# Silu on ScalarE in place of Tanh and VectorE's product, and the scan's exponentials in one step

**Trace summary.** The page is one execution under the profiler, slowest core; times in us unless marked ns, Lnnn a source line. Parts: engine busy times, 40 slices in busy tenths (PEclk is TensorE's granted clock), DMA queues, the critical chain, the costliest instruction groups (busy, mean ns, idle before and its releaser), DMA issues.

```text
span 1151.4 us, 20805 instructions
## 1 busy us (share of the span) xinstructions
PE 1019.6 (89%) x6592; PEld 916.4 (80%) x6596; DVE 732.9 (64%) x1145; ACT 514.7 (45%) x986; POOL 692.6 (60%) x539
## 2 busy tenths in 40 slices
PE   6999998889999799989889968799999999999970
PEld 5899998678988688878779857677898888988860
DVE  5744558988758989758898657741544654355416
ACT  5454554345454444443543554244434653456312
POOL 6978767868556878467687555534443335342415
PEclk9999999999999999999999978889999999999995
DMA  5344451211321312312212231000323232232106
GB/s 174 112 151 139 141 191 47 83 47 56 114 81 55 115 51 70 124 48 81 89 51 93 102 137 67 1 1 16 124 82 109 69 114 77 97 94 87 53 20 215
DMA packets 54062, 102.99 MB, mean 89 GB/s; under 512 B 9530, under 2 KB 27500, under 8 KB 51692
## 3 DMA queue, kind: packets, MB, share of 16 engines
q1 hardware_dynamic: 47596, 84.13, 22.8%
q0 software_dynamic: 6400, 17.99, 4.2%
HBM read 80.44 MB, written 23.76 MB: 90 GB/s over the span
## 4 chain that ended last, share of the span: by engine, by line
PE 62%; DVE 12%; issue 12%; POOL 7%; ACT 5%; DMA 2%; DVEq 0%; POOLq 0%; ACTq 0%; SPq 0%
PE y_ps L805 15%; PE proj_ps L618 14%; PE val_ps L630 6%; PE proj_ps L790 6%; PE y_ps L661 6%; PE mixed_ps L652 4%; PE y_ps L806 3%; PE score_ps L642 2%; POOL w_slot L429 2%; POOL sq_sum L503 2%; ACT hid_p L1006 2%; PE mixed_ps L790 2%; PE score_ps L790 2%; DVE new_d L1179 1%; ACT square L903 1%
## 5 line engine op out<-in xcount | busy, mean ns | idle before, releaser
L618 PE MATMUL proj_ps<-x_all,w_slot 128*128 (+1 forms) x1164 | 299.4, 402 | 10.8 <-DVE x_all L1308 9.2
L618 PEld LDWEIGHTS proj_ps<-x_all,w_slot 128*128 128x128 f32 x1164 | 212.0, 191 | 50.3 <-DVE x_all L1308 9.2
L429 POOL TENSOR_TENSOR w_slot<-w_stage,w_slot 128x512 fp32r<-128x512 f32 (+1 forms) x166 | 204.4, 1255 | 3.0 <-ACT w_slot L960 3.0
L805 PEld LDWEIGHTS y_ps<-w_p,hid_p 128*128 128x128 f32 x1344 | 171.3, 199 | 26.8 <-issue 26.8
L805 PE MATMUL y_ps<-w_p,hid_p 128*128 128x256 f32 x1344 | 182.4, 294 | 11.2 <-issue 10.4
L503 POOL TENSOR_TENSOR sq_sum<-sq_sum,square 128x512 f32<-128x512 f32 x64 | 83.5, 1305 | 148.3 <-ACT square L903 146.3
L536 POOL TENSOR_TENSOR w_p<-stage,w_p 128x2048 fp32r<-128x2048 f32 x16 | 74.2, 4640 | 106.7 <-ACT wd_p L1014 99.9
L630 PE MATMUL val_ps<-w_slot,x_st 128*128 128x256 f32 x768 | 106.8, 290 | 19.3 <-DVE v_sb L1099 10.0
L1006 ACT ACTIVATE full<-proj_ps,b_sb 128x320 f32<-128x320 f32 (+1 forms) x80 | 48.0, 600 | 168.0 <-PE proj_ps L790 144.6
L661 PE MATMUL y_ps<-wo,gated 128*128 128x256 f32 (+1 forms) x768 | 108.6, 292 | 14.4 <-POOL gated L506 14.4
L897 ACT ACTIVATE tanh_qk<-proj_ps 128x512 f32<-128x512 f32 x130 | 77.2, 597 | 89.3 <-PE proj_ps L618 89.3
(11 more groups left out here) (199 smaller groups left out, 1701.0 us busy)
## 6 DMA issues: line engine op xcount, KB each, us to landing
w_stage<-in_wp SPq DMA_DIRECT2D x100, 256.0 KB, 3.0
stage<-in_w SPq DMA_DIRECT2D x16, 1024.0 KB, 5.0
w_stage<-in_wp SPq DMA_DIRECT2D x66, 128.0 KB, 2.5
wo_stage<-in_wout SPq DMA_DIRECT2D x33, 256.0 KB, 2.7
slot_rows<-init_row POOLq DMA_DIRECT2D x8, 650.0 KB, 5.7
rows_in<-slot_rows SPq DMA_DIRECT2D x8, 650.0 KB, 4.1
expert_out<-init_row POOLq DMA_DIRECT2D x8, 512.0 KB, 6.1
part<-expert_out SPq DMA_DIRECT2D x8, 512.0 KB, 7.4
```

Of the source, the lines that this page charges most:

```text
L429: g_.tensor_tensor(out=w_slot[1][:, a:b], in0=w_stage[:, a:b], in1=w_slot[0][:, a:b].bitcast(F32), op=ALU.subtract).then_inc(s["w_split"], 1)
L618: m = nc.tensor.matmul(proj_ps[bank][:], w_slot[i][:, a:a + HD], x_all[k][:, c:c + 1, bass.ds(g * GT, GT)].rearrange("p a t -> p (a t)"), ...
L805: nc.tensor.matmul(to, hid[i][:, f, t], w2_p[k][:, f * C:(f + 1) * C], start=(f == i == k == 0), stop=False)
```

**Old kernel.**

- median time of 3 runs: 1156.63 us (1155.77 to 1159.06)
- span of the profiled execution: 1151.4 us
- TensorE, VectorE, ScalarE, GpSimd busy, whole span: 1019.6, 732.9, 514.7, 692.6 us
- the same from 176 to 660 us (groups 1 to 3 with mixing steps): 439.91, 393.46, 218.10, 347.03 of 484 us
- Tanh of q and k, of v (ScalarE, x130, x64): 77.2 us, 38.2 us
- granted clock of TensorE from 176 to 660 us: 0.98

**Computes.**

```python
qkv = silu(einsum('bnf,of->bno', x, w_qkv))            # q, k, v of every head
gate = sigmoid(einsum('bnf,of->bno', x, w_gate))
...                                                     # out = (q k^T * decay) v
out = norm_w * (out * rsqrt(mean(out * out) + EPS))
x = layernorm(x + einsum('bno,fo->bnf', gate * out, w_out))
...
def step(carry, kv_t):                                  # _wkv: k is x, v is ctx
    p, q, o = carry
    no = maximum(o, u + kt);  A = exp(o - no);  E = exp(u + kt - no)
    y = (A * p + E * vt) / (A * q + E)
    no2 = maximum(w + o, kt); A2 = exp(w + o - no2); E2 = exp(kt - no2)
    return (A2 * p + E2 * vt, A2 * q + E2, no2), y
x = layernorm(x + y)
x = layernorm(x + moe(x))                               # 8 experts, 2 per token, and a shared one
```

**Patch.** Queries, keys and values become one `Silu` on ScalarE, from PSUM into the tile that the matmuls read, and that instruction frees the bank; VectorE's `scaled` is gone, and with it the tiles tanh_qk and tanh_v. The mask is a plain product (the 0.125 has nothing left to take back). Gates stay as Tanh, with VectorE's `1 +`. The four large exponentials of the scan, which stood in two steps of ScalarE (at `keep_arg_d` and `new_terms`), are done in one new step, `exps`, between `exp_args_d` and `new_terms`; later steps move on by one place. The decays of heads 2 to 15, made within the first pair, are made before the first queries.

```diff
@@ -58,7 +58,7 @@
 
 
 PLACES = 4
-STEPS = ("ms sum1 stats1 x1 key0 key1 top diff keep_arg exp_args keep_arg_d exp_args_d new_terms num den den_kept "
+STEPS = ("ms sum1 stats1 x1 key0 key1 top diff keep_arg exp_args keep_arg_d exp_args_d exps new_terms num den den_kept "
          "num_kept num_new quot1 quot2 quot3 mix0 mix1 x2 x2T0 x2T1 logits choice places").split()
 AT = {name: n for n, name in enumerate(STEPS)}
 assert len(STEPS) <= PLACES * NP
@@ -196,9 +196,9 @@
             wo_stage = sb("wo_stage", [P, 2, C])
             wo = [sb(f"wo{i}", [P, 2 * 2, C], F32R) for i in range(2)]
             dist, sq_sum = sb("dist", [P, T]), sb("sq_sum", [P, GT])
-            tanh_v, v_sb = sb("tanh_v", [P, GB // 2, 2 * HD]), sb("v_sb", [P, GB, 2 * HD])
-            tanh_qk, tanh_g, q_sb, k_sb, masked, square = (
-                [sb(f"{n}{r}", [P, GT]) for r in range(2)] for n in "tanh_qk tanh_g q_sb k_sb masked square".split())
+            v_sb = sb("v_sb", [P, GB, 2 * HD])
+            tanh_g, q_sb, k_sb, masked, square = (
+                [sb(f"{n}{r}", [P, GT]) for r in range(2)] for n in "tanh_g q_sb k_sb masked square".split())
             gated_full = sb("gated_full", [P, GT])
             gated = [[sb(f"gated{r}{i}", [P, GT], F32R) for i in range(2)] for r in range(2)]
 
...
@@ -892,9 +892,14 @@
 
         @block.scalar
         def _(act):
-            def tanh(n, bank, to, of, done="tanh_done"):
+            def silu(n, bank, to, of):
+
                 act.wait_ge(s[bank + "_done"], ONE + n)
-                nc.scalar.activation(to, of, ACT.Tanh, scale=0.5).then_inc(s[done], 1)
+                nc.scalar.activation(to, of, ACT.Silu).then_inc(s[bank + "_free"], 1)
+
+            def tanh_gate(n, bank, to, of):
+                act.wait_ge(s[bank + "_done"], ONE + n)
+                nc.scalar.activation(to, of, ACT.Tanh, scale=0.5).then_inc(s[bank + "_free"], 1)
 
             def squares(it, r):
                 act.wait_ge(s["mixed_done"], 2 * it + r + 1)
@@ -912,8 +917,9 @@
                             act.wait_ge(s["x2T_st"], ONE + 16 * m)
                             act.wait_ge(s["logit_done"], ONE + m)
                         nc.scalar.copy(key[:, c * GT:(c + 1) * GT], turn_ps[:]).then_inc(s["key_copied"], 1)
-                for n, (when, keep, new) in enumerate(((AT["keep_arg_d"], keep_e, new_e), (AT["new_terms"], keep_d, new_d))):
-                    if at == when:
+                if at == AT["exps"]:
+
+                    for n, (keep, new) in enumerate(((keep_e, new_e), (keep_d, new_d))):
                         act.wait_ge(s["args_done"], 2 * m + n + 1)
                         nc.scalar.activation(keep[:], keep[:], ACT.Exp, scale=-1.0)
                         nc.scalar.activation(new[:], new[:], ACT.Exp).then_inc(s["exps_done"], 1)
@@ -930,25 +936,24 @@
                 it = g * NP + hp
                 def half_values(h):
 
-                    act.wait_ge(s["val_free"], ONE + 2 * it + h)
-                    tanh(2 * it + 1 + h, "val", tanh_v[:], val_ps[:])
+                    silu(2 * it + 1 + h, "val", v_sb[:, h * GB // 2:(h + 1) * GB // 2, :], val_ps[:])
                 half_values(0)
-                tanh(3 * it + 2, "proj0", tanh_g[0][:], proj_ps[0][:], "proj0_free")
+                tanh_gate(3 * it + 2, "proj0", tanh_g[0][:], proj_ps[0][:])
                 mixing(0)
                 half_values(1)
-                tanh(3 * it + 2, "proj1", tanh_qk[1][:], proj_ps[1][:])
-                tanh(3 * it + 3, "proj0", tanh_qk[0][:], proj_ps[0][:])
+                silu(3 * it + 2, "proj1", q_sb[1][:], proj_ps[1][:])
+                silu(3 * it + 3, "proj0", k_sb[1][:], proj_ps[0][:])
                 squares(it, 0)
                 split_lead("g0", it + 2)
                 split_lead("v", it + 2)
                 lead_wo(it + 1)
                 mixing(1)
-                tanh(3 * it + 3, "proj1", tanh_g[1][:], proj_ps[1][:], "proj1_free")
+                tanh_gate(3 * it + 3, "proj1", tanh_g[1][:], proj_ps[1][:])
                 split_lead("qk1", it + 2)
                 split_lead("g1", it + 2)
                 mixing(2)
-                tanh(3 * it + 4, "proj0", tanh_qk[0][:], proj_ps[0][:])
-                tanh(3 * it + 4, "proj1", tanh_qk[1][:], proj_ps[1][:])
+                silu(3 * it + 4, "proj0", q_sb[0][:], proj_ps[0][:])
+                silu(3 * it + 4, "proj1", k_sb[0][:], proj_ps[1][:])
                 squares(it, 1)
                 split_lead("qk0", it + 3)
                 mixing(3)
@@ -977,16 +982,13 @@
 
             act.wait_ge(s["dve_const"], 2)
             decays(range(0, 2))
+            decays(range(2, NH // 2 + 1))
+            decays(range(NH // 2 + 1, NH))
             for j in range(2):
-                tanh(1, f"proj{j}", tanh_qk[j][:], proj_ps[j][:])
+                silu(1, f"proj{j}", [q_sb, k_sb][j][0][:], proj_ps[j][:])
             split_lead("qk0", 2)
             lead_wo(0)
-            def other_decays(place):
-                if place in (1, 2):
-                    middle = NH // 2 + 1
-                    decays(range(2, middle) if place == 1 else range(middle, NH))
-
-            pair(0, 0, other_decays)
+            pair(0, 0, lambda place: None)
             with act.Fori(1, NP) as hp:
                 pair(0, hp, lambda place: None)
             with act.Fori(1, NG) as g:
@@ -1093,18 +1095,12 @@
             chain = Count(dve, s["dve_chain"])
             link = chain.link
 
-            def scaled(n, r, to, ps, done):
-
-                dve.wait_ge(s["tanh_done"], n)
-                v.scalar_tensor_tensor(out=to, in0=r, scalar=1.0, in1=ps, op0=ALU.add, op1=ALU.mult).then_inc(s[done], 1)
-
             def mask(it, hp, r):
                 dve.wait_ge(s["score_done"], 2 * it + r + 1)
 
-                v.scalar_tensor_tensor(
-                    out=masked[r][:].rearrange("p (b t) -> p b t", t=T), in0=score_ps[:].rearrange("p (b t) -> p b t", t=T),
-                    scalar=0.125, in1=decay[:, bass.ds(2 * hp + r, 1), :].to_broadcast([P, GB, T]),
-                    op0=ALU.mult, op1=ALU.mult).then_inc(s["masked_done"], 1)
+                v.tensor_tensor(
+                    masked[r][:].rearrange("p (b t) -> p b t", t=T), score_ps[:].rearrange("p (b t) -> p b t", t=T),
+                    decay[:, bass.ds(2 * hp + r, 1), :].to_broadcast([P, GB, T]), ALU.mult).then_inc(s["masked_done"], 1)
 
             def gate(it, r):
 
@@ -1276,24 +1272,17 @@
 
             def pair(g, hp, mixing, last=False):
                 it = g * NP + hp
-                def half_values(h):
-                    scaled(6 * it + 3 + h, tanh_v[:], v_sb[:, h * GB // 2:(h + 1) * GB // 2, :], val_ps[:], "val_free")
-                half_values(0)
                 mask(it, hp, 0)
                 scale_wo(it + 1, hp + 1)
                 mixing(0)
-                half_values(1)
                 if last:
 
+                    dve.wait_ge(s["val_done"], ONE + 2 * it + 2)
                     stationary((g + 1) % NG)
-                scaled(6 * it + 5, tanh_qk[1][:], q_sb[1][:], proj_ps[1][:], "proj1_free")
-                scaled(6 * it + 6, tanh_qk[0][:], k_sb[1][:], proj_ps[0][:], "proj0_free")
                 gate(it, 0)
                 mixing(1)
                 mask(it, hp, 1)
                 mixing(2)
-                scaled(6 * it + 7, tanh_qk[0][:], q_sb[0][:], proj_ps[0][:], "proj0_free")
-                scaled(6 * it + 8, tanh_qk[1][:], k_sb[0][:], proj_ps[1][:], "proj1_free")
                 gate(it, 1)
                 mixing(3)
 
@@ -1315,9 +1304,6 @@
             v.tensor_scalar(dist[:], dist[:], 0.0, None, ALU.max).then_inc(s["dve_const"], 1)
             dve.wait_ge(s["x_split"], 1)
             stationary(0)
-            for j in range(2):
-                scaled(j + 1, tanh_qk[j][:], [q_sb, k_sb][j][0][:], proj_ps[j][:], f"proj{j}_free")
-
             dve.wait_ge(s["const_ld"], 16 * 4)
             scale_wo(0, 0)
             def other_tokens(place):
```

More of the change, by code:

```diff
@@ L231, in decoder_layer @@
             "wo_scaled wo_lead wo_split gated_split w_lead w_split x_split x_lead proj0_done proj1_done "
-            "proj0_free proj1_free val_done val_free score_done masked_done tanh_done mixed_done square_done "
+            "proj0_free proj1_free val_done val_free score_done masked_done mixed_done square_done "
             "gated_done sq_added sq_zeroed y_done y_evac ms_done ms_evac "
```

**Outcome.** Change in run time: +2.8%.

The kernel after takes 1190.22 us (median of 4 runs, 1189.12 to 1192.98) against 1157.85 us for the kernel before on the same chip: ratio 1.028, 95% interval 1.0257 to 1.0303. It is 2.8% slower.

A forecast was written before the change was run, and what follows sets the result against it. It took TensorE to bound the kernel from 176 to 660 us, waiting mostly for VectorE. Gains of 22 us (14, 5, 3) less costs of 9 (5, 2, 2) made it 13 us faster: 1144 us, range 1128 to 1157.

The forecast's parts named there:

- the sum: Whole kernel: gains of 22 us less costs of 9 us, 13 us faster.
- Gate, mask and mixing steps 2 us earlier, 14 us of waits saved: Pairs from 176 to 660 us: gate no longer behind two VectorE products; 16 TensorE waits for masked and gated shrink two thirds.
- its way to slower: All twelve table loads (15.4 us) land on the path, GpSimd holds the gated tile: about 1166 us; chance of slower 0.12.
- Shorter hand-overs in all pairs, 5 us: ScalarE to the matmuls, all 32 pairs: shorter hand-overs may give 5 us more.
- Four table loads in each group, and the second half of the values held up: Gathered exponentials, three groups: loads of 1.283 us; values held behind two loads and four exponentials, 6.8 us; cost 5 us.
- the small softmax's loads: ScalarE's table loads for the small softmax: a cost of 2 us.
- the 10 us of waits for v_sb would not be won: TensorE's v_sb waits: 3.33 us lost at the gathered place returns as a wait with masked, 1 to 2 us longer.
- The decays ahead of the first queries, 2 us: Kernel start: decays now standing ahead of the first queries cost 2 us.
- the 22 us of gain in the sum: Gains: 14 us from masked and gated waits, 5 us from hand-overs, 3 us from waits for w_slot and issue.

**Why the prediction was wrong.**

It forecast 1144 us, 13 us faster; measured were 1190.22 us, 32.4 us slower.

**The step that failed: the sum had no term for the new step.** It priced table loads, exponentials and hand-overs, and took the new step for a name, while inserting it moves every later step of the scan and the routing by one place of the pair on all engines. This is the main cause of the outcome: an empty step put into the kernel before, with nothing else changed, made it take 1201.3 us in place of 1156.56, and the change with its exponentials at the old step new_terms, so that no later step moves, took 1157.55 us. Most of it sits in one hand-over. GpSimd's product for the tile mix slipped from ahead of three weight splits of a pair to behind them, 10.9 us later by the two timelines; TensorE's turn of mix moved by a projection and the scores alone, some 3.6 us, and waited 6.9 us in each of three groups, 20.6 us in all, then ran its next twelve projections at a granted clock that began at 0.50. With the steps from the exponentials to that product put back by a place and the rest left as the change has it, the kernel took 1162.51 us; with every step where the change has it and that product made by VectorE, 1176.12 us, the three waits down from 6.9 to 3.2 us each. The diff and the order of the mixing steps on each engine held all that was needed to see it.

On the half clock: the granted clock was 1.00 ahead of the 6.87 us wait and 0.50 behind it. The Trainium skill, "TensorE: Matmul & The Clock Gate", Part 1, says that an idle TensorE falls to half its clock and gets it back by being busy. The trace agrees: 0.50 from the end of the wait at 289.5 us to 294.0 us, with TensorE busy, then 1.00 from 294.5 us on.

**Gate, mask and mixing steps 2 us earlier, 14 us of waits saved: this did not come.** The prediction took the two products that VectorE no longer makes for what held its gate. With all steps at their old places TensorE still waited 11.5 us for masked (11.3 before) and 17.7 us for gated (11.8 before). What holds the gate is ScalarE's square of the mixed product: in the first pair of group 1 the gate started 1.89 us after TensorE began that product, before and with the change's steps at their old places alike, behind 0.38 us of idle time in the one and 5.82 us in the other. 36 of the 48 gates in groups 1 to 3 stand like this, so the mixing step and the mask behind them came no earlier either: the mask of that pair started 8.21 us behind the product in both, and TensorE waited 2.9 us for it in both. The other 12 gates started 0.4 to 1.2 us earlier, and GpSimd, which takes the tile up next, passed on at most 0.5 us of it: just ahead of the exponentials of group 1 it took up the gated tile 6.30 us after TensorE began the mixed product, in the kernel before and in this one alike, since two scatters and the running sum stood ahead of it. The prediction had named GpSimd as part of its way to slower, and gave it too little weight.

**Shorter hand-overs in all pairs, 5 us: not seen where they should show most plainly.** Group 0 has no mixing steps; it ended at 167.1 to 169.1 us in the five kernels that have the change's group 0, against 164.2 and 165.3 us in the two that have the old one, though its first scores started only some 2 us later (17.89 against 15.80 us in the change and before). TensorE was busy without a break there in the kernel before (90.00 us from 60 to 150 us), so a tile that is ready sooner only waits longer for its turn.

**Four table loads in each group, and the second half of the values held up: right in kind, the size not pinned down.** The prediction gave the loads at the exponentials and the values behind them 5 us and the small softmax's loads 2 us. The same kernel with Tanh for Silu, which needs none of these loads, took 9.0 us less by the medians; in the two profiled executions groups 1 to 3, where the twelve loads stand, were 2.9 us shorter. That the 10 us of waits for v_sb would not be won was too gloomy by a little: 6.8 us remained in the change, before another product. The 1.283 us of a load agree with the Trainium skill, "ScalarE: Activation LUTs", section "What ACT_TABLE_LOAD costs". The Trainium skill adds, in the same section, a drain of about 1380 ns to each switch. The trace shows none here: one exponential ended at 235.95, the load ran from 235.97 to 237.25 and the next Silu began at 237.26 us.

**The decays ahead of the first queries, 2 us: about that much was lost there, but mostly to a load that the sum did not count.** TensorE's first scores started at 15.80 us before and at 17.89 us in the change, behind a wait of 1.9 us. With Tanh for Silu and the decays still ahead they started at 16.27 us, so the decays alone delay them by some 0.5 us, and the switch from the decays' Exp to Silu, a load of 1.28 us, makes up most of the rest. Group 0 ended 3.5 us later than before; part of that goes with TensorE's granted clock, 0.96 from 20 to 60 us against 1.00 before.

Of the 22 us of gain in the sum, the runs show about 8, and those only without the table loads (1148.51 us with Tanh for Silu, against 1156.56 us before); with Silu and its loads nothing is left: the change without its step is as fast as before (ratio 1.0007, 0.9986 to 1.0028), and the step that the sum left out added the loss.

**What to carry to other kernels.**

In a kernel whose engines do numbered steps at fixed places of a loop, a new step is a change of all steps behind it, on every engine, and a place is worth a different time on each: follow every hand-over of a moved step in the trace (who writes, at which place, behind which work; who reads, at which place) before pricing what the step does. Work taken from an engine brings its next instruction forward only if that work held it: VectorE's gate waited for ScalarE's square before and after. And it shortens a wait only if the next engine in the chain is free to go on; look at what the next one does between the old hand-over and its own start. To find such a loss, put the empty step into the old kernel, and compare waits that did not exist before, not busy times, which fell here by 117 us on VectorE while the kernel got slower.

**What the hardware showed that was not expected.**

A switch of ScalarE's table cost 1.28 us and nothing visible beside it, between instructions that stood directly against it on both sides. One wait of 6.87 us on TensorE cost more than its length: the twelve projections behind it took 4.74 us, at a granted clock of 0.50 that rose to 1.00 near their end, against 3.02 us; the other two waits of that length gave 4.91 and 4.92 us. Waits of 3.21 us at the same place, in the kernel with the product on VectorE, did not always do so: twice the clock stayed at 1.00 and the projections took 3.01 and 3.00 us, once it fell to 0.50 and they took 5.41 us.
